# Order of the second input loads: pairs 1, 0, 2, 3 instead of 0, 1, 2, 3

### Which function is being tuned?

```python
def _L0_attn_ref(x, ...):
    for i in range(4):
        residual = x
        ...                                   # linear attention a
        x = _ln(a + residual, ln1_s[i], ln1_b[i])
        residual = x
        h = jax.nn.gelu(x @ W1[i] + b1[i])
        f = jax.nn.gelu(h @ W2[i] + b2[i])
        x = _ln(f + residual, ln2_s[i], ln2_b[i])
    return x

x = L0_attn_x
x = _layernorm(x + _L0_attn_ref(x, ...))      # outer residual: the input once more
x = _layernorm(x + _L0_ffn_ref(x, ...))
```

### Which lines change?

The second loads of pairs 1 and 0 change places in SyncE's queue. Waits, transfers and all work on the other engines stay as they are.

```diff
-            for p in range(PAIRS):
+            for p in (1, 0, 2, 3):
                 input_again(p)
             store(0, 0)
             store(0, 1)
```

### What does the profiler show before the change?

The page is one execution under the profiler, slowest core; times in us unless marked ns, Lnnn a source line. Parts: engine busy times, 40 slices in busy tenths (PEclk is TensorE's granted clock), DMA queues, the critical chain, the costliest instruction groups (busy, mean ns, idle before and its releaser), DMA issues.

```text
span 494.5 us, 6587 instructions
## 1 busy us (share of the span) xinstructions
PE 446.0 (90%) x2074; PEld 311.1 (63%) x2074; DVE 405.1 (82%) x1421; ACT 379.6 (77%) x511; POOL 13.9 (3%) x19
## 2 busy tenths in 40 slices
PE   8688999999999999999899999999994998889980
PEld 6457566656664676557555756575663755879980
DVE  5989799959987998699869996999785679974487
ACT  3989877888989898988798979888882626869314
POOL 0000000000000000000000000000000023030000
PEclk9988999999999999999999999999997999999996
DMA  8100000000100000000000000000002011000003
GB/s 289 53 2 0 22 2 0 0 2 1 42 0 23 1 1 1 0 23 21 2 1 0 2 0 0 1 2 0 1 10 77 1 42 43 1 1 22 2 23 128
DMA packets 5362, 10.41 MB, mean 21 GB/s; under 512 B 848, under 2 KB 1872, under 8 KB 5328
## 3 DMA queue, kind: packets, MB, share of 16 engines
q1 hardware_dynamic: 5040, 9.47, 5.7%
q10 hardware_dynamic: 288, 0.52, 0.3%
HBM read 7.90 MB, written 2.10 MB: 20 GB/s over the span
## 4 chain that ended last, share of the span: by engine, by line
DVE 41%; PE 33%; ACT 18%; issue 6%; DMA 1%; POOL 0%; DVEq 0%; SPq 0%; ACTq 0%; POOLq 0%
DVE stats L766 7%; PE tile L1204 5%; PE tile L1200 5%; PE tile L1246 5%; PE tile L1201 5%; DVE nt L773 4%; PE tile L1317 4%; DVE y L907 3%; PE tile L1227 3%; ACT y L362 3%; ACT nt L396 3%; ACT y L367 2%; DVE y L912 2%; PE tile L1306 2%; DVE y L876 2%
## 5 line engine op out<-in xcount | busy, mean ns | idle before, releaser
L1227 PE MATMUL tile<-h,w 128*128 128x512 f32 x256 | 113.9, 595 | 0.9 <-ACT h L388 0.7
L1200 PE MATMUL tile<-xh,wh 128*128 128x512 f32 x224 | 99.1, 442 | 12.2 <-DVE y L920 6.5
L1201 PE MATMUL tile<-xh,wl 128*128 128x512 f32 x224 | 90.1, 402 | 0.0
L388 ACT ACTIVATE h<-tile,vec 128x1024 f32<-128x1024 f32 x64 | 71.0, 1117 | 22.8 <-PE tile L1204 22.1
L1227 PEld LDWEIGHTS tile<-h,w 128*128 128x128 f32 x256 | 47.4, 190 | 54.8 <-issue 51.7
L1204 PE MATMUL tile<-xl,wh 128*128 128x512 f32 x224 | 71.9, 402 | 0.7 <-DVE xl L795 0.4
L1200 PEld LDWEIGHTS tile<-xh,wh 128*128 128x128 f32 x224 | 43.6, 195 | 31.2 <-DVE y L920 6.8
L396 ACT ACTIVATE nt<-tile,work 128x128 f32<-128x128 f32 x140 | 50.6, 480 | 14.5 <-DVE work L730 14.5
L766 DVE BATCH_NORM_STATS2 stats<-tile 128x6 f32<-128x128 f32 x256 | 52.8, 279 | 0.0
L1204 PEld LDWEIGHTS tile<-xl,wh 128*128 128x128 f32 x224 | 42.1, 190 | 13.3 <-DVE xl L795 3.1
L1201 PEld LDWEIGHTS tile<-xh,wl 128*128 128x128 f32 x224 | 43.7, 195 | 9.3 <-issue 2.2
(11 more groups left out here) (176 smaller groups left out, 673.9 us busy)
## 6 DMA issues: line engine op xcount, KB each, us to landing
x<-x_t SPq DMA_DIRECT2D x7, 512.0 KB, 5.0
out_r<-x SPq DMA_DIRECT2D x8, 256.0 KB, 2.0
raw_u<-layers SPq DMA_DIRECT2D x4, 256.0 KB, 3.3
w<-layers SPq DMA_DIRECT2D x4, 256.0 KB, 3.4
raw_a<-layers SPq DMA_DIRECT2D x4, 192.0 KB, 2.9
x<-x_t ACTq DMA_DIRECT2D x2, 256.0 KB, 3.9
wo<-layers SPq DMA_DIRECT2D x4, 64.0 KB, 4.8
fc<-fc_t SPq DMA_DIRECT2D x1, 256.0 KB, 6.5
```

The lines of the kernel that those rows point to most:

```text
L388: act.activation(h[:, p, j * PAIR:(j + 1) * PAIR], tile[slot_of(t, "h", p, j)][:, :], ACT.Gelu_apprx_tanh, bias=vector(t // 2, B1 + j)).th ...
L1200: pe.matmul(dst, wh[:, w0:w0 + P], xh[:, part(n, p, at)], start=True, stop=False)
L1201: pe.matmul(dst, wl[:, w0:w0 + P], xh[:, part(n, p, at)], start=False, stop=False)
L1227: mm = pe.matmul(dst, w2[:, (t - 1) // 2 % 2, j * P:(j + 1) * P], h[:, p, j * PAIR + at:j * PAIR + at + BANK], start=(j == 0), stop=(j == ...
```

### How long did it take before?

| | before |
|---|---|
| median of 3 runs | 497.49 us |
| profiled execution | 496.25 us |
| its span | 494.5 us |
| TensorE (PE) busy | 446.0 us (90%) |
| VectorE (DVE) busy | 405.1 us (82%) |
| ScalarE (ACT) busy | 379.6 us (77%) |
| GpSimd (POOL) busy | 13.9 us (3%) |
| second loads `x<-x_t` (4, 512 KB each), issue to landing | 3.9 to 5.0 us |

### What was expected?

Bound by one transfer, pair 1's second load queued behind pair 0's: 6.5 us idle plus 2.8 us slow clock make 9.3 us; 9.1 us taken off, 497.49 - 9.1 = 488.4 us, range 487.0 to 490.8 us.

### What happened to the run time?

Change in run time: -1.5%.

The changed kernel takes 490.71 us (median of 4 runs, 488.53 to 491.03) against 497.84 us before (median of 4 runs, 496.57 to 498.43). The ratio is 0.9851, with a 95% interval of 0.9816 to 0.9886 (it is formed from all the runs; that of the two medians is 0.9857). That is 7.1 us less, where 9.1 us less had been forecast, and the median lies 0.1 us inside the upper end of the range, 490.8 us. The profiled execution took 490.57 us with a span of 488.8 us, against a span of 494.5 us before.

A forecast was written before the change was run, and what follows sets the result against it.

The forecast's parts named there:

- 6.5 us of idle time, off the path: TensorE's wait for the tile that VectorE's outer sum of pair 1 frees: 6.55 us idle, forecast to vanish.
- 2.8 us of slow clock: TensorE behind that wait: granted clock 0.50 (1.2 GHz) for 5.60 us, about half of it lost, forecast to be regained.
- everything behind moves up together: All work after the outer norm's statistics was to come earlier by the same amount; 9.1 us taken off the time.
- The retained slack: VectorE's slack before the outer norm's statistics: 3.72 us, forecast to shrink to about 0.9 us as TensorE gains 2.8 us.
- The named way to no gain: VectorE waits in pair 0's bias addition or loses to GpSimd's addition; time stays 497.5 us; within 0.3%: chance 0.03.

### Why was the prediction right, and where it put the gain up to 2 us too high?

**The main cause of the gain.** Pair 1's second input load no longer queues behind pair 0's. In the old order it was issued after pair 0's last residual sum, and VectorE idled 6.79 us at pair 1's outer sum. In the new one the sum starts without idle time, its operand ready 14 us before. The stretch from pair 1's residual sum to the outer statistics of pair 0 fell from 47.58 us to 38.27 and 38.22 us in two traces. That is 9.3 us less, and the forecast had 6.5 us of idle time and 2.8 us of slow clock there, 9.3 us in all. With the load early, but the bias addition held back, 1.41 us of idle time came back and the kernel took 1.4 us more than the new order as it is. So the time follows the start of that one sum.

**The step "6.5 us of idle time, off the path" held.** In the old order with extra matmuls on TensorE during the wait, so that its clock stayed up, the same stretch took 45.05 and 45.06 us in two traces: 6.8 us more than in the new order. It is 6.8 and not 6.5 since TensorE's next matmul now starts 6.79 us sooner after the transposes before it; the 6.55 us of the forecast are counted from the modelled end of those transposes. The timed runs agree as far as they reach. With TensorE also kept busy in both orders during its idle time of some 2.5 us in the tail (the second batch's last norm), the ratios to the kernel before were 0.9937 for the old order and 0.9809 for the new. The difference, 0.0128 of 498 us, is 6.4 us, give or take 1.7. It is taken across two sets of runs, each against its own runs of the kernel before.

**The step "2.8 us of slow clock" was right in kind and somewhat too large.** The forecast took half of the 5.6 us at 1.2 GHz as lost. But the matmuls there start every 0.43 us at the half clock and every 0.23 us at the full one, so some 45% is lost and not 50%, 2.5 us: just what the stretch fell by (47.58 to 45.05 us) when TensorE was kept busy. And it was read from one trace, in which TensorE ran 5.5 us at 1.2 GHz behind the wait. In another trace of the old order, after the same 6.5 us of idle time, it was 3.6 us, worth 1.5 us of the stretch (46.56 against 45.06). The tail filled in both, the old order took 497.34 us with the wait left idle and 495.15 us with it filled: 2.2 us over the timed runs. The Trainium skill's page "TensorE: Matmul & The Clock Gate", Part 1, describes the low clock as the default state that activity lifts, and warns that the number of matmuls at the low clock varies with the run, which it says of the start of a kernel. These two traces show the same in the middle of one: 5.5 and 3.6 us behind one and the same wait.

**The step "everything behind moves up together" held for the work and the waits, but not for the clock.** The stretch to the tail took 25.28 us before and 25.38 us after, the last one 64.52 and 64.56. But in the tail TensorE idles some 2.5 us, and behind that its clock fell to 1.2 GHz in all three traces of the new order left unfilled. There 8.4 us of work took 9.4 to 10.0 us. With 1.9 us of this idle time filled by repeated matmuls, the stretch was back at 8.38 us and the kernel took 488.66 us instead of 489.82. The same filling in the old order gave 0.85 us, and the median of the mean granted clocks of its runs was 0.9735 against 0.970 without it. So most of these 1.2 us may be lost in the old order too, and how much of the dip belongs to the change is not shown. Both orders filled in the tail, the change is worth 0.9984 - 0.9809 = 0.0175 of 498 us, 8.7 us, give or take 1.5. Left as they are, it was 8.1 us when the changed kernel was run once more, and 7.1 us at first. The interval of the first, 0.9816 to 0.9886, reaches from 5.7 to 9.2 us and holds all of these numbers. So of the 2 us between the forecast and the first result, 0.4 us lie between 9.1 and 8.7, 0.6 us between 8.7 and 8.1, and 1.0 us between the two measurements of one and the same kernel. None of the three is clear of the noise. That the first median fell inside the range, by 0.1 us, was in part luck.

**The retained slack held.** VectorE's 3.72 us before the outer statistics were expected to shrink to 0.9 us and shrank to 0.65. It would have been 1.15 us, as in the old order with TensorE kept busy, but for a new wait of 0.49 us of VectorE's residue subtraction for ScalarE, which the old wait had hidden. That wait delayed nothing: the stretch of the main cause was as short with it (38.22 us) as without it, when the held-back bias addition hid it (39.64 less 1.41 us).

**The named way to no gain did not come.** VectorE's bias addition of pair 0 had no wait, and GpSimd's addition, now at 356 us beside VectorE's work, cost about 0.07 us: the residual sum that it overlaps took 1.27 us instead of 1.20.

**What stays open.** Filling the old wait alone gave 0.8 us, filling the tail alone 0.85, and both 3.0. It looks as if the clock falls elsewhere more often once it hasn't fallen behind the wait. The mean granted clock of the timed runs speaks for it: filling the old wait alone left its median at 0.975 against 0.974 in the runs beside it, while with the tail filled the same step took it from 0.9735 to 0.9805. So most executions with the old wait alone filled seem to have lost elsewhere the clock that they had won. The two comparisons come from two chips, though, and there the runs of the kernel before differ already (0.974 and 0.970). That the other place is the tail, as the time with both filled suggests, no trace shows: the one trace with the old wait alone filled had no dip in the tail, but it took 496.21 us where the median was 497.08 us. The intervals of the three ratios also overlap with a plain sum. Whether the tail's dip follows from the earlier history of the clock or from the new timing wasn't settled.

### What carries over to other kernels?

In a queue worked in program order, as SyncE's here, the wait of one entry holds back all behind it: put the entries in the order in which their waits are satisfied, not in the order of their index. When a wait of TensorE is removed, add the time lost to the half clock behind it to the gain (2.2 us on top of 6.4 here), but take it from more than one execution, price it by the spacing of the same matmuls at both clocks, and look for the next idle time of the same engine, since the clock can fall there too. A single trace can be off by 2 us in parts that the change never touches; cutting both traces at landmarks keeps these apart from the change.

### What did the runs show of the hardware that had not been expected?

Some short VectorE instructions stand still beside GpSimd's. The timelines of VectorE and GpSimd in the kernel before:

```profile
415.17 0.24 DVE L724 SCALAR_TENSOR_TENSOR work<-work 128x8 f32<-128x8 f32 x2
415.37 1.13 DVE L737 TENSOR_SCALAR work<-work 128x8 int32<-128x8 int32 x2
416.41 2.46 DVE L741 TENSOR_TENSOR work<-work 128x8 f32<-128x8 f32 x2
```

```profile
415.35 1.12 POOL L297 TENSOR_SCALAR x<-x,vec 128x1024 f32<-128x1024 f32 x1 [7.18 <-DMA x<-x_t]
416.44 2.40 POOL L304 TENSOR_TENSOR nt<-nt,cb 128x1024 f32<-128x1024 f32 x1
```

Two pairs of 8-column instructions that take 0.24 to 0.28 us a pair elsewhere took 1.13 and 2.46 us, about the lengths of the two GpSimd instructions. In the old order with the tail filled, GpSimd's pair started 0.2 us later against VectorE's work, and the standstill moved one instruction on with it:

```profile
415.50 0.25 DVE L737 TENSOR_SCALAR work<-work 128x8 int32<-128x8 int32 x2
415.70 1.13 DVE L741 TENSOR_TENSOR work<-work 128x8 f32<-128x8 f32 x2
416.75 2.44 DVE L744 SCALAR_TENSOR_TENSOR work<-work 128x8 f32<-128x8 f32 x2
```

```profile
415.69 1.13 POOL L297 TENSOR_SCALAR x<-x,vec 128x1024 f32<-128x1024 f32 x1 [7.48 <-DMA x<-x_t]
416.79 2.39 POOL L304 TENSOR_TENSOR nt<-nt,cb 128x1024 f32<-128x1024 f32 x1
```

The Trainium skill's page "SBUF — State Buffer", section "Who interferes with whom", says that a VectorE instruction with two inputs in SBUF contends with a GpSimd instruction that reads SBUF, and one in a two-port mode with any of GpSimd's, over a shared pair of ports, and that the one that issues first holds the pair to its end while the other is blocked. The traces agree: the VectorE pairs that are held end within 0.1 us of GpSimd's instructions, while 16 statistics instructions with one input, in PSUM, partly beside GpSimd's bias addition at 356 us took 3.26 us, as in the kernel before without it (3.25 us). Whether the held instruction with one input (L737) ran in a two-port mode, no view shows. The standstill costs an estimated 3.1 us (1.13 + 2.46 - 2 x 0.24) on VectorE. The norm work concerned is on the chain of waits, and the 2.5 us of idle time of TensorE in the tail end with it. It is the same in both orders, so it is no part of the result. Moving these two GpSimd instructions elsewhere was not tried.
